# A two-layer graph network on one core: the setup rewritten, the list of long tiles moved into the first layer, the source features stored in halves

## The diff under test

The host lays out the edge records (six words: source, target, four harmonics) as an input, so that loading, interleaving and storing them in setup goes. The first edges of the tiles, found on VectorE, are transposed on TensorE into `starts`, where before they went to DRAM and back. The list of long tiles is no longer made in setup: VectorE and TensorE work it out at the start of the first layer's block, and GpSimd writes it out in steps 40 to 43. The split of the edge features goes over 128 partitions (98 before), in two halves of the features, with three stores (one before). Eighteen small transfers into `fc1_parts` and `b2_parts` go from SP to ScalarE, behind its casts. Large memsets on GpSimd are cut to the padding columns, and `ee_sb` is filled by ScalarE. `sources` becomes two arrays of 160 columns, each with its own store; the one-hot reads the target as an integer. Some node operations of the first layer go over 100 partitions (128 before).

```diff
-    sources = nc.dram_tensor("sources", [N, 2 * D], F32, kind="Internal").ap()
-    start_tab = nc.dram_tensor("start_tab", [1, LISTED], I32, kind="Internal").ap()
-    edge_rec = nc.dram_tensor("edge_rec", [EP, REC], I32, kind="Internal").ap()
+    sources = nc.dram_tensor("sources", [2, N, D], F32, kind="Internal").ap()
...
         def _(sp):
             sp.dma_start(last_i[:, :], row_last.partition_broadcast(P)).then_inc(s_last, 16)
+            sp.dma_start(e_buf[:, :, :], ee[0].rearrange("f (p r) -> p f r", p=P)).then_inc(s_ee, 16)
...
-            sp.dma_start(raw_sd[:, :, :], sd.rearrange("(p r) c -> p r c", p=P)).then_inc(s_raw, 16)
-            sp.dma_start(raw_sh[:, :, :], sh.rearrange("(p r) c -> p r c", p=P)).then_inc(s_raw, 16)
...
-            sp.dma_start(ee_parts.rearrange("g (p r) -> p g r", p=EQ), e_parts[:, :, :]).then_inc(s_parts, 16)
-            sp.wait_ge(s_rec, 1)
-            for k in range(TC):
-                sp.dma_start(start_tab[:, k * P:(k + 1) * P].rearrange("a p -> p a"), rec_i[:, k, 1:2]).then_inc(s_list, 16)
-            sp.dma_start(long_num, tot_i[0:1, :]).then_inc(s_list, 16)
-            sp.wait_ge(s_recs, 1)
-            sp.dma_start(edge_rec.rearrange("(p r) c -> p r c", p=P), recs[:, :, :]).then_inc(s_list, 16)
-            sp.wait_ge(s_list, 16 * (3 + TC))
-            sp.wait_ge(s_scat, 16 * TC)
-            sp.dma_start(starts[:, :], start_tab).then_inc(s_starts, 16)
-            sp.wait_ge(s_starts, 16)
+            for g in range(PARTS):
+                sp.wait_ge(s_cast, 2 * (g + 1))
+                sp.dma_start(ee_parts[g * nf:(g + 1) * nf, :].rearrange("f (p r) -> p f r", p=P), e_parts[:, g * nf:(g + 1) * nf, :]).then_inc(s_parts, 16)
...
         def _(act):
+            act.wait_ge(s_ones, 1)
+            act.copy(ee_sb[:, :, :, :].rearrange("p s j (h e) -> p (s j h) e", h=2), one_rows[0:SW, :].unsqueeze(1).to_broadcast([SW, 2 * PAIR * (RING + 1), P]))
             act.wait_ge(s_ee, 16)
             for g in range(PARTS):
-                hold(act, s_rest, g)
-                act.copy(e_parts[:, g * nf:(g + 1) * nf, :], e_buf[:, :, :]).then_inc(s_cast, 1)
+                for k in range(2):
+                    hold(act, s_rest, 2 * (g - 1) + k + 1)
+                    act.copy(e_parts[:, g * nf + k * nf // 2:g * nf + (k + 1) * nf // 2, :], e_buf[:, eh[k], :]).then_inc(s_cast, 1)
+            act.wait_ge(s_wparts, 1)
+            for g in range(PARTS):
+                for i in range(PARTS):
+                    at = (g * PARTS + i) * nf
+                    act.dma_start(fc1_parts[at:at + nf, :], w_parts[0:nf, g, :]).then_inc(s_stack, 16)
...
         def _(pool):
-            pool.memset(xn[:, :, :, :], 0.0)
-            pool.memset(v["xg"][:, :, :, :], 0.0)
-            pool.memset(ee_sb[:, :, :, :], 1.0)
+            pool.memset(xn[:, :, :, D:XW], 0.0)
+            pool.memset(xg[:, :, :, D:XW], 0.0)
...
-            dve.wait_ge(s_raw, 32)
-            dve.tensor_copy(recs[:, :, 0], raw_sd[:, :, 0])
...
+            dve.tensor_scalar(low[:, :], low[:, :], ok[:, 0:1], None, ALU.mult).then_inc(s_to_pe, 1)
+            dve.wait_ge(s_from_pe, 2)
+            dve.tensor_copy(starts[:, :], agg_ps[0:TC, 1, 0:P])
...
         def _(pe):
+            pe.transpose(agg_ps[0:TC, 1, 0:P], low[:, 0:TC], ident[:, :]).then_inc(s_from_pe, 1)
...
+class LongTiles:
+    def vector(self, dve):
+        link(dve.tensor_tensor(num[:, :], low[:, TC:2 * TC], low[:, 0:TC], ALU.subtract))
...
+        dve.tensor_copy(self.rec_i[:, :, :], rec[:, :, :]).then_inc(self.s_rec, 1)
+    def sync(self, sp):
+        sp.wait_ge(self.s_rec, 1)
+        sp.dma_start(self.long_num, self.tot_i[0:1, :]).then_inc(self.s_list, 16)
+    def gpsimd(self, pool, k):
+        if k == 0:
+            pool.wait_ge(self.s_rec, 1)
+        pool.indirect_dma_start(out=self.long_tab, out_offset=bass.IndirectOffsetOnAxis(ap=self.pos_i[:, k:k + 1], axis=0),
+                                in_=self.rec_i[:, k, :], in_offset=None, bounds_check=LISTED - 1, oob_is_err=False).then_inc(self.s_scat, 16)
+    def listed(self, eng):
+        eng.wait_ge(self.s_list, 32)
+        eng.wait_ge(self.s_scat, 16 * TC)
...
                     sp.dma_start(rows_of(new_dram, t), xo[0:NT, t.slot, :, 0:D]).then_inc(stored[t.slot], 16)
-                    sp.dma_start(rows_of(sources, t), ev[0:NT, t.slot, :, :, :].rearrange("p j k c -> p j (k c)")).then_inc(stored[t.slot], 16)
+                    for k in range(2):
+                        sp.dma_start(rows_of(sources[k], t), ev[0:NT, t.slot, :, k, :]).then_inc(stored[t.slot], 16)
...
+                if (u := T(LIST_AT)) and first and u.n < TC:
+                    long_tiles.gpsimd(pool, u.n)
...
-                    rows = win[:, t.slot, 0:b, 1:2].bitcast(F32).to_broadcast([P, b, NT])
+                    rows = win[:, t.slot, 0:b, 1:2].to_broadcast([P, b, NT])
...
+            if first:
+                long_tiles.vector(dve)
             run_steps(step)
```

More of the change, by code:

```diff
@@ L49 @@
 CHUNKS = EP // P
-REC = 7
+REC = 6
 LISTED = 512
@@ L65 @@
 BESIDE = 4
+LIST_AT = 40
 class Turn:
@@ L155, in build @@
         win = sb("win", [P, S1, PAIR, REC], I32)
-        starts = sb("starts", [1, LISTED], I32)
+        starts = sb("starts", [TC, P], I32)
+        tile_i = sb("tile_i", [P, TC], I32)
+        bound = sb("bound", [P, 2 * TC])
+        full = sb("full", [P, 2 * TC])
+        low = sb("low", [P, 2 * TC])
+        steps = sb("steps", [P, CHUNKS])
+        ones = sb("ones", [P, P])
+        upper = sb("upper", [P, P])
+        ok = sb("ok", [P, 1])
+        s_list = sem("s_list")
+        s_vec = sem("s_vec")
+        s_to_pe = sem("s_to_pe")
+        s_from_pe = sem("s_from_pe")
+        links = [0]
         ee_sb = sb("ee_sb", [SW, S1, PAIR, 2 * P], BF16)
@@ L200, in build @@
         setup(nc, ctx, sb, sem, dict(locals()))
-        for layer, (node_rows, edge_rows, new_dram) in enumerate([(x, x, xmid), (xmid, sources.rearrange("n (k c) -> (n k) c", k=2), out)]):
+        long_tiles = LongTiles(nc, sb, sem, dict(locals()))
+        for layer, (node_rows, edge_rows, new_dram) in enumerate([(x, x, xmid), (xmid, sources[0], out)]):
             one_layer(nc, ctx, layer, node_rows, edge_rows, new_dram, dict(locals()))
@@ L215, in setup @@
     ee, ee_parts, fc1_parts = v["ee"], v["ee_parts"], v["fc1_parts"]
+    long_tab, starts, agg_ps = v["long_tab"], v["starts"], v["agg_ps"]
     nf = ee[0].shape[0]
[L218 to L221, removed]
@@ L222, in setup @@
-    agg_ps = v["agg_ps"]
+    e_buf = v["ev"][:, :, :, :, :].rearrange("p s j k c -> p (s j k c)")[:, 0:nf * ROW].rearrange("p (f r) -> p f r", r=ROW)
+    e_parts = (v["hT"][:, :, :].rearrange("p s c -> p (s c)")[:, 0:PARTS * nf * ROW // 2].bitcast(BF16)
+               .rearrange("p (g r) -> p g r", r=ROW))
+    tile_i, bound, full, low, steps, ones, upper = (v[k] for k in ("tile_i", "bound", "full", "low", "steps", "ones", "upper"))
     iv = sb("iv", [P, 4 * P], I32)
     step_i = sb("step_i", [P, CHUNKS], I32)
-    steps = sb("steps", [P, CHUNKS])
@@ L240, in setup @@
     part = sb("part", [P, 2 * TC])
-    low = sb("low", [P, 2 * TC])
     bad = sb("bad", [P, 1])
[L243 to L252, removed]
+    ok = v["ok"]
     dflt = sb("dflt", [1, 4], I32)
-    raw_sd = sb("raw_sd", [P, ROW, 2], I32)
@@ L266, in setup @@
     s_parts = sem("s_parts")
-    s_fc2 = sem("s_fc2")
     s_wparts = sem("s_wparts")
     s_stack = sem("s_stack")
-    s_recs = sem("s_recs")
-    s_starts = sem("s_starts")
     s_iota = sem("s_iota")
+    s_ones = sem("s_ones")
     s_w = sem("s_w")
-    s_tab = sem("s_tab")
-    s_vec = sem("s_vec")
+    s_vec = v["s_vec"]
     s_full = sem("s_full")
[L277 to L283, removed]
+    s_found = [sem(f"s_found{k}") for k in range(2)]
+    s_to_pe, s_from_pe = v["s_to_pe"], v["s_from_pe"]
+    s_list = v["s_list"]
     nw = len(w)
+    count = v["links"]
+    eh = [slice(0, nf // 2), slice(nf // 2, nf)]
     with nc.Block() as block:
@@ L350, in _ @@
                 pool.indirect_dma_start(out=found_i[:, k, :], out_offset=None, in_=dst_rows,
[L351 to L357, removed]
+                                        in_offset=bass.IndirectOffsetOnAxis(ap=full_i[:, k:k + 1], axis=0)).then_inc(s_found[k // TC], 16)
         @block.vector
         def _(dve):
-            count = [0]
             def link(ins):
@@ L367, in link, with remainder @@
                 dve.wait_ge(s_vec, count[0])
+            def remainder(g):
+                for k in range(2):
+                    dve.wait_ge(s_cast, 2 * g + k + 1)
+                    dve.tensor_tensor(e_buf[:, eh[k], :], e_buf[:, eh[k], :], e_parts[:, g * nf + k * nf // 2:g * nf + (k + 1) * nf // 2, :],
+                                      ALU.subtract).then_inc(s_rest, 1)
+            dve.wait_ge(s_iota, 1)
+            dve.tensor_scalar(bound[:, 0:TC], tile_i[:, :], float(NT), None, ALU.mult)
```

(131 more changed lines are left out.)

160 lines of the change are left out of this document (58 added, 102 removed).

## The computation

```python
h = relu(layernorm(x))
s, v = h[:, :64], h[:, 64:].reshape(n, 32, 3)
xs, xv = s @ W1_s / 8, einsum('nmc,mk->nkc', v, W1_v) / sqrt(32)
w = silu(edge_embed @ fc_w1 + fc_b1) @ fc_w2 + fc_b2          # one row per edge
m0_a = w_ss * xs[src] * sh0 ...                                # m1_a, m1_b, m0_b alike
agg = segment_sum(concatenate([m0_a, m0_b, m1_a, m1_b]), dst, n)
out = agg @ W2 + h @ Wsc                                       # per block
x = x + h + gated(silu, out)
```

## The kernel as it stood

| what | value |
|---|---|
| time, median of 3 (lowest, highest) | 2620.4 us (2619.82, 2622.44) |
| the profiled execution: its time, its span | 2619.57 us, 2617.8 us |
| granted TensorE clock, mean | 0.981 |
| busy: TensorE, VectorE, ScalarE, GpSimd | 2413.1, 2346.5, 1909.4, 1954.0 us |
| TensorE busy, 0 to 90 us | 1.6 us |
| first layer's loop, 140 to 1600 us, TensorE busy | 1420.15 of 1460 us |
| second pass of the first layer and start of the second, 1660 to 1720 us, TensorE busy | 21.7 of 60 us |
| second layer's loop, 1800 to 2560 us, TensorE busy | 760.00 of 760 us |

### One profiled run, no edit

How to read it: one execution, slowest core, us unless ns; L and a number is a source line. 1 busy time by engine, 2 the same in 40 slices (tenths; PEclk the granted TensorE clock), 3 DMA queues, 4 the chain that set the end, 5 groups by cost and what they waited for, 6 DMA issues and landing times. The chain is left out here.

```text
span 2617.8 us, 93014 instructions
## 1 busy us (share of the span) xinstructions
PE 2413.1 (92%) x27323; PEld 2317.7 (89%) x27323; DVE 2346.5 (90%) x10157; ACT 1909.4 (73%) x5020; POOL 1954.0 (75%) x2035
## 2 busy tenths in 40 slices
PE   0599999999999999999999999489999999999996
PEld 0499999999999999999999999389999999999996
DVE  7599999999999999999999998179999999999995
ACT  1499999999999999999999999234444444444442
POOL 3688888888888888888888887156666666666661
PEclk9999999999999999999999999689999999999998
DMA  5244444444444444444444443156666666666662
GB/s 139 67 117 119 121 119 117 121 119 117 123 119 115 122 121 116 121 119 118 122 118 119 120 119 98 39 135 169 170 170 164 165 163 164 164 164 163 165 165 74
DMA packets 564122, 337.83 MB, mean 129 GB/s; under 512 B 220808, under 2 KB 546036, under 8 KB 563493
## 3 DMA queue, kind: packets, MB, share of 16 engines
q1 hardware_dynamic: 462385, 216.12, 32.5%
q0 software_dynamic: 48736, 83.76, 12.8%
q10 hardware_dynamic: 52500, 32.01, 4.0%
HBM read 199.56 MB, written 132.08 MB: 127 GB/s over the span
## 5 line engine op out<-in xcount | busy, mean ns | idle before, releaser
L690 POOL DMA_INDIRECT xg<-in_x,win x501 | 720.4, 1438 | 159.9 <-issue 147.6
L690 POOL DMA_INDIRECT xg<-sources,win x501 | 556.2, 1110 | 354.4 <-issue 167.3
L1175 PE MATMUL out_ps<-w_out,aggT 128*100 128x64 f32 (+2 forms) x6012 | 620.8, 253 | 1.8 <-ACT aggT L1010 1.2
L1175 PEld LDWEIGHTS out_ps<-w_out,aggT 128*100 128x100 f32 x6012 | 593.5, 168 | 3.6 <-issue 2.2
L1161 PE MATMUL agg_ps<-sel,msg 128*128 128x100 f32 x4512 | 574.2, 277 | 5.5 <-DVE msg L848 5.4
L1161 PEld LDWEIGHTS agg_ps<-sel,msg 128*128 128x128 f32 x4512 | 536.9, 193 | 7.0 <-DVE msg L848 7.0
L1010 ACT COPY aggT<-agg_ps 128x600 f32<-128x600 f32 x377 | 248.0, 658 | 125.7 <-PE agg_ps L1161 92.0
L702 POOL TENSOR_TENSOR rs<-ve,neghalf 128x4 f32<-128x4 f32 x251 | 271.5, 1082 | 20.9
L976 ACT ACTIVATE hn<-xn,nmr,rs 128x192 f32<-128x192 f32 x501 | 244.1, 535 | 57.5 <-DVE nmr L791 57.5
L996 ACT COPY xw_sb<-xw_ps 128x192 f32<-128x192 f32 x251 | 80.1, 319 | 271.1 <-PE xw_ps L1149 271.1
L1032 ACT ACTIVATE h<-xo,nmr,rs 100x192 f32<-100x192 f32 x501 | 246.7, 541 | 2.8 <-DVE nmr L896 2.8
(11 more groups left out here) (157 smaller groups left out, 5774.6 us busy)
## 6 DMA issues: line engine op xcount, KB each, us to landing
sources<-ev SPq DMA_DIRECT2D x250, 250.0 KB
xn<-in_x SPq DMA_DIRECT2D x250, 125.0 KB
xmid<-xo SPq DMA_DIRECT2D x250, 125.0 KB
ev<-xmid SPq DMA_DIRECT2D x250, 125.0 KB
ev<-sources SPq DMA_DIRECT2D x250, 125.0 KB
out<-xo ACTq DMA_DIRECT2D x250, 125.0 KB
win<-edge_rec SPq DMA_DIRECT2D x1002, 3.5 KB
ee_sb<-ee_parts SPq DMA_DIRECT2D x501, 18.0 KB
```

Source lines behind the costliest of these rows:

```text
L690: pool.indirect_dma_start(out=xg[:, t.slot, j, 0:D], out_offset=None, in_=edge_rows, in_offset=bass.IndirectOffsetOnAxis(ap=win[:, t.slot, ...
L1175: ins = pe.matmul(rows[0:NT, j, c0:c1], aggT[:, t.half, j, k, :], w[f"out{k}_"][:, :], start=fresh, stop=True, skip_group_check=not fresh)
```

## Expected

The prediction took the setup, which nothing overlaps, as what the change shortens: first window near 43 to 45 us instead of 77.85, 33 to 35 us less, loops keeping pace, second pass about even; so 2586 us, between 2576 and 2599.

## Measured

The edit saved 1.1% of the run time.

| what | before | after |
|---|---|---|
| time, median of 4 executions each | 2620.11 us | 2591.09 us |
| ratio of the two, 95% interval | | 0.9887 (0.9870 to 0.9904) |
| span of the profiled execution | 2617.8 us | 2589.5 us |
| first window of edges asked for | 77.85 us | 39.97 us |
| VectorE's first work on node rows | 87.82 us | 49.78 us |

A forecast was written before the change was run, and what follows sets the result against it.

The forecast's parts named there:

- The setup sets the time: Setup, which nothing overlaps: whatever ends it sooner shortens the whole by as much, if the loops keep pace; 33 to 35 us.
- The end of the new setup: Setup: casts end near 28 us, eighteen small transfers on ScalarE near 40, first window asked for near 43 to 45.
- the old setup's chain: Setup before: features at 20.07 us, casts and subtractions, first edges, list from 47.42, record store until 68.66, scattered writes, starts through DRAM.
- The four writes should fit beside this: First layer's loop: the second store of sources and the list's four scattered writes should fit, with DMA's share at 0.46.
- The second passes: Second pass: gains and loses about a microsecond.
- The other side: First layer's loop: integer one-hot operand or doubled stores cost 0.2 us in 250 steps, 50 us; near 2636 us; slower 0.04.
- The predicted 34 us: Setup: first window near 43 to 45 us instead of 77.85, stated as 33 to 35 us less.

## Afterwards

### Why the prediction was right, and where its terms were off

**The setup sets the time: right, and the main cause.** The prediction read that nothing overlaps the setup, so whatever ends it sooner shortens the whole. The kernel became 29.0 us faster because its setup became 38 us shorter. The first window is asked for at 39.97 us instead of 77.85, and the copy of sums of step 4 comes 38.74 us sooner; the loops keep 6.17 and 3.49 us a step. Built up from the kernel before, the first window stood at 77.85 us, with records from the host at 74.36, with the first edges transposed on chip as well at 65.96, with the list moved into the layer at 51.30, and with the rest (features asked for early, split in halves over 128 partitions, fewer memsets, small transfers on ScalarE) at 39.97. So 3.5, 8.4, 14.7 and 11.3 us, in that order, and of the last 11.3 the early features alone are worth 7.3 (what the window loses when they are asked for last); in the other order the parts weigh differently, since chains run side by side: with the list alone put back into the finished change the window moved by 6.9 us and the time by 0.4 us, to 2590.72.

**The end of the new setup: right in its cause, 3 to 5 us too late in its size.** The prediction had it end with the casts of the edge features on ScalarE and the eighteen small transfers behind them, so that the first window is asked for near 43 to 45 us; it was at 39.97. With the features asked for last the window came 7.3 us later and the time was 2596.14 us, so that chain does set the end. The casts ended at 25.3 us, not near 28, and the issues of the transfers, predicted at 12 to 13 us, took 13.2 us, but from the start of the last cast, 23.82, not from its end.

**What the prediction took the old setup's chain to be: partly wrong, without harm to the sum.** It put GpSimd's wait until 68.66 us, ahead of the four scattered writes of the list, down to the store of the records, as the profile does. With the records laid out by the host alone the wait lasted until 65.22, since four stores of 128 single words each had not landed; without these as well it ended at 57.79. Two things were due 3.4 us apart, and the profile names the last.

**"The four writes should fit beside this": the step that failed.** The four scattered writes of the list, put into four steps of the first layer's loop, cost 5.1 us: these steps took 6.89 to 7.65 us instead of 6.17. With the list put back into the setup alone no step of the loop lost anything. The prediction argued from shares of busy time over the whole loop and did not look at GpSimd, there the least busy engine (1295 of 1460 us). But a write takes 2.1 us on GpSimd with its issue, ahead of the reciprocal roots for which VectorE then waits 1.35 and 1.75 us in the first two of these steps, and in a loop in which TensorE is busy for 1420 of 1460 us the delay is not made up later: the gain stood at 33.65 us at step 44 and at 33.60 at the last. Set eight steps apart, the writes cost 0.9 us each instead of 1.3.

**The last steps of the first layer: not in the prediction.** 3.1 us went there. Up to the fall of TensorE's clock to its lower level the steps were as far ahead as in the loop (33.60 us); behind it they lost 3.1 us. The clock is the cause that the trace shows: one step's thirty-six products took 2.62 us at the higher level before and 4.81 at the lower after, and ScalarE's wait for them grew from 1.87 to 4.06 us; the next step lost the other 0.9. In eight traces, one of each kernel, the last rows come later the earlier the clock falls, from 18.57 us behind the last copy of sums (clock fallen at 10.3) to 21.67 (at 4.2).

Whether the change itself moves the fall is open. Two kernels, the changed one with the features asked for last and the old setup with the list in the layer, had one execution each at a mean granted clock of 0.981 and one at 0.979, and the former was 3.4 and 3.3 us shorter, as much as is in question here. All four executions of the changed kernel were at 0.979, eighteen of the kernel before at 0.980 to 0.982. The Trainium skill, "TensorE: Matmul & The Clock Gate", section "Part 1: The HAM clock gate", says that a monitor sets the level by how busy TensorE has been recently, and that its window does not reset when a kernel starts, which would let the moment of the fall differ between executions; no run here tests that.

**The second passes: predicted as even but for about a microsecond.** They and the start of the second layer cost 2.1 us: 0.5 up to the copy of sums in the first layer's, 0.8 from there to the second layer's first steps, 0.8 behind the second layer's loop. The first two vary by as much without an edit there: with the scattered writes set apart, which alters nothing in that stretch, 1.3 us came back. The double store of sources, the waits for the list and the earlier load of the node rows in the second layer were not run one by one.

**The other side did not occur.** An integer operand in the one-hot and the doubled stores, at 0.2 us a step, were the prediction's way to a slower kernel; with both in the layers behind the old setup the step stayed at 6.17 us.

So 38.7 us from the setup and the first steps, less 5.1, 3.1 and 2.1 us given back, is the 28.4 us between the spans. The predicted 34 us had the setup 3 to 5 us too small and no term for the 10.3 us given back: the mechanism was right, but that the time fell so near the forecast is in part luck, since the two errors point opposite ways.

### What to carry to other kernels

A block that nothing overlaps is worth its length in full, but it is several chains side by side: take one away and the next is due soon after, so cost each chain by its own last landing, not by the one line of a profile that names the wait. Work moved out of such a block into a loop is free where an engine waits anyway and is paid for where others wait on it: the list's arithmetic hid under the first gather, while its four writes, put ahead of an operation that every step waits for, took back 5.1 of the 6.9 us by which the first window came sooner for the move. Follow one instruction per step through both traces and subtract: the table that results shows each place where a gain is lost. Before a loss of some microseconds is put down to an edit, compare several executions of one kernel.

### What the runs showed of the hardware

- Stores of many single words are slow to land: with the old setup and records from the host, four stores of 128 words of 4 bytes, issued from 55.10 us on, held their waiter until 65.22; without them the waiter went on 2.0 us after the issue of one store of a single word.
- TensorE's products follow its clock: twelve products of one step took 1.33 us with a granted clock of 1.00 (2.4 GHz) and 2.42 us with 0.50 (1.2 GHz). TensorE was busy for 4.52 of the 7 us before the clock fell.
- GpSimd and VectorE hold each other up. With the old setup a gather's issue on GpSimd that takes 0.95 us alone took 5.30 us beside a subtraction of 4.40 us on VectorE, and ended 0.83 us behind it (28.00 and 27.17 us). In the kernel before, VectorE's first operation took 10.40 us beside GpSimd's large memsets and ended 0.22 us behind the last of them (12.32 and 12.10 us); the same operation took 0.22 us in the changed kernel. The Trainium skill, "SBUF — State Buffer", section "SBUF: two separate sides", says that these two engines share a pair of ports as an exclusive lock; the trace agrees, since each time the one that was held up ended about its own time alone behind the other. VectorE's operation and the last memset, from the kernel before:

```profile
1.92 10.40 DVE L370 TENSOR_SCALAR ident<-iv 128x128 f32<-128x128 int32 x1 [1.92 <-POOL tile_i L338]
...
8.17 3.93 POOL L343 MEMSET ee_sb<- 96x4608 bf16 x1
```
